# Final LSTM states turned by TensorE as two fp32r halves in PSUM instead of a GpSimd sum and a turn, and a new split of the normalisation

## The diff under test

`h_sum` and its semaphore go. A turn of one batch is now two matmuls with the state half as the stationary operand (read with a stride of B elements) and the fp32r identity as the moving one, which add in PSUM. TensorE waits for the final states itself. GpSimd normalises batches 2 and 3 of each chunk, ScalarE batches 0 and 1. GpSimd's loop has only the normalising left.

```diff
-            pe.wait_ge(hsum_out, c + 1)
+            wait_final_states(pe, c)
+            if c == 0:
+                pe.wait_ge(ident_r_made, 1)
+            turn_parts(c, gate_bank_of(x, I)).then_inc(hT_made, 1)
+
+        def turn_parts(c, target):
+
             for b in range(NB):
-                last = nc.tensor.transpose(gate_bank_of(x, I)[:, b * D:(b + 1) * D], h_sum[c % SLOTS][:, b, :], ident[:, :])
-            last.then_inc(hT_made, 1)
+                rows = target[:, b * D:(b + 1) * D]
+                nc.tensor.matmul(rows, H_hi[:, :, c * NB + b], ident_r[:, :], start=True, stop=False)
+                last = nc.tensor.matmul(rows, H_lo[:, :, c * NB + b], ident_r[:, :], start=False, stop=True)
+            return last
...
-        POOL1 = slice(3, NB)
-        BY_ACT = range(0, 3)
+        POOL1 = slice(2, NB)
+        BY_ACT = range(0, 2)
...
-            def sum_of_halves(c):
-                k = c % SLOTS
-                wait_final_states(pool, c)
-                need(pool, hT_made, c + 1 - SLOTS)
-                nc.gpsimd.tensor_tensor(h_sum[k][:, :, :].rearrange("p b t -> p t b"), H_hi[:, :, batches_of(c)].bitcast(F32),
-                                        H_lo[:, :, batches_of(c)].bitcast(F32), ALU.add).then_inc(hsum_out, 1)
...
             for c in range(EARLY):
-                sum_of_halves(c)
-            for c in range(EARLY):
-                if c == EARLY // 2:
-                    for ahead in range(SLOTS):
-                        sum_of_halves(EARLY + ahead)
                 early_rstd(pool, c, c % RING)
                 normalise(c)
-            for j in range(EARLY + LN_END, CHUNKS + LN_END):
-                if j < CHUNKS:
-                    sum_of_halves(j)
-                normalise(j - LN_END)
+            for c in range(EARLY, CHUNKS):
+                normalise(c)
...
                 if c is not None:
                     k = c % SLOTS
-                    pe.wait_ge(hsum_out, c + 1)
+                    wait_final_states(pe, c)
                     need(pe, res_out, c + 1 - SLOTS)
-                    for b in range(NB):
-                        last = nc.tensor.transpose(hT_bank[k][:, b * D:(b + 1) * D], h_sum[k][:, b, :], ident[:, :])
-                    last.then_inc(hT_made, 1)
+                    turn_parts(c, hT_bank[k]).then_inc(hT_made, 1)
                 aggregate(j - AGG2)
```

More of the change, by code:

```diff
@@ L181, in build @@
         x1 = gnn2.tile("x1", [128, B, D])
-        h_sum = [gnn2.tile(f"h_sum{k}", [128, NB, T]) for k in range(SLOTS)]
         res = [gnn2.tile(f"res{k}", [128, NB, D]) for k in range(RING)]
@@ L233, in build @@
         ident_r_made, x1_hi_out, x1_lo_out = sem("ident_r_made"), sem("x1_hi_out"), sem("x1_lo_out")
-        hsum_out, hT_made, res_out = sem("hsum_out"), sem("hT_made"), sem("res_out")
+        hT_made, res_out = sem("hT_made"), sem("res_out")
         half_made, early_var_out, early_rstd_out = sem("half_made"), sem("early_var_out"), sem("early_rstd_out")
```

## What the kernel has to compute

```python
x = _layernorm(x + _L0_gnn_ref(x, adj, ...), axis=-1)      # L0: two graph layers, four LSTMs
x = _layernorm(x + _L1_gnn_ref(x, adj, ...), axis=-1)      # L1:
    agg = jnp.einsum('nm,bmd->bnd', A_hat, features)
    h = jax.nn.relu(_batchnorm(agg.reshape(-1, d) @ W1.T + b1, g1, be1))
    out = _batchnorm(h @ W2.T + b2, g2, be2)
```

## Baseline

| what | before |
|---|---|
| median of 3 runs | 423.45 us (423.28 to 423.62) |
| profiled execution, its own time | 423.68 us |
| its span in the trace | 421.5 us |
| TensorE busy | 401.2 us (95%) |
| VectorE busy | 346.7 us (82%) |
| ScalarE busy | 299.7 us (71%) |
| GpSimd busy | 118.4 us (28%) |
| `h_sum` on GpSimd, 16 times | 21.5 us, 1351 ns each |
| normalising on ScalarE, x3 of one chunk | 1.25 us |
| normalising on GpSimd, subtract and multiply of one batch | 0.40 us and 0.40 us |

### One profiled run, no edit

One profiled execution on the slowest core, in us unless ns is written; L12 is line 12 of the kernel. 1 busy time (PEld: TensorE's weight loads), 2 busy tenths in 40 slices (PEclk: granted clock), 3 DMA queues, 4 the chain that ended last, 5 costly groups with the idle time before them and its releaser, 6 DMA issues.

```text
span 421.5 us, 5910 instructions
## 1 busy us (share of the span) xinstructions
PE 401.2 (95%) x1927; PEld 312.0 (74%) x1927; DVE 346.7 (82%) x790; ACT 299.7 (71%) x559; POOL 118.4 (28%) x203
## 2 busy tenths in 40 slices
PE   8999999999999999999999999999988999999971
PEld 7788888877878889999998788877865665344651
DVE  2549998899979779788786677799996999898897
ACT  3467676678669567586765555853688999896497
POOL 1645400000000000000000000043784786599582
PEclk9999999999999999999999999999999999999997
DMA  6323210000100000000000000001101220000045
GB/s 186 126 95 102 75 51 0 2 0 2 50 1 2 0 0 2 0 2 1 2 0 0 2 0 0 2 0 50 52 8 50 95 79 23 0 1 2 17 184 199
DMA packets 9037, 15.39 MB, mean 37 GB/s; under 512 B 1200, under 2 KB 2608, under 8 KB 9008
## 3 DMA queue, kind: packets, MB, share of 16 engines
q1 hardware_dynamic: 7488, 12.48, 9.1%
q0 software_dynamic: 656, 2.10, 1.5%
q10 hardware_dynamic: 864, 0.46, 0.4%
HBM read 10.83 MB, written 4.19 MB: 36 GB/s over the span
## 4 chain that ended last, share of the span: by engine, by line
PE 65%; DVE 19%; ACT 9%; issue 4%; DMA 1%; POOL 1%; ACTq 0%; DVEq 0%; POOLq 0%
PE bank L564 8%; PE bank L566 8%; PE bank L565 8%; PE bank L986 6%; PE bank L576 5%; PE bank L578 5%; PE bank L577 5%; ACT normed L797 3%; PE bank L365 3%; PE bank L356 3%; PE bank L351 3%; DVE st L755 3%; PE bank L345 3%; ACT gate L619 3%; DVE bst L1168 2%
## 5 line engine op out<-in xcount | busy, mean ns | idle before, releaser
L619 ACT ACTIVATE gate<-bank,gate_bias 128x512 f32<-128x512 f32 (+1 forms) x182 | 114.7, 669 | 50.7 <-PE bank L578 50.7
L888 POOL TENSOR_TENSOR h_sum<-H_hi,H_lo 128x512 f32<-128x512 f32 x16 | 21.5, 1351 | 232.8 <-DVE H_lo L683 225.5
L564 PE MATMUL bank<-H_hi,w_hi 128*128 128x512 f32 (+1 forms) x182 | 71.0, 390 | 1.9 <-DVE res L1153 0.9
L566 PE MATMUL bank<-H_hi,w_lo 128*128 128x512 f32 (+1 forms) x182 | 70.5, 388 | 0.0
L565 PE MATMUL bank<-H_lo,w_hi 128*128 128x512 f32 (+1 forms) x182 | 70.5, 387 | 0.0
L651 DVE TENSOR_TENSOR cell_in<-gate,gate 128x512 f32<-128x512 f32 (+1 forms) x32 | 21.5, 671 | 34.2 <-ACT gate L619 34.2
L576 PE MATMUL bank<-state_hi,w_hi 128*128 128x512 f32 (+1 forms) x128 | 49.0, 383 | 0.1
L578 PE MATMUL bank<-state_hi,w_lo 128*128 128x512 f32 (+1 forms) x128 | 48.8, 381 | 0.0
L577 PE MATMUL bank<-state_lo,w_hi 128*128 128x512 f32 (+1 forms) x128 | 48.7, 381 | 0.0
L625 ACT ACTIVATE cell_tanh<-cell 128x512 f32<-128x512 f32 (+1 forms) x50 | 30.6, 612 | 19.2 <-DVE cell L661 17.7
L564 PEld LDWEIGHTS bank<-H_hi,w_hi 128*128 128x128 f32 x182 | 34.2, 188 | 9.6 <-issue 2.0
(11 more groups left out here) (132 smaller groups left out, 876.3 us busy)
## 6 DMA issues: line engine op xcount, KB each, us to landing
xr<-in_x_dram SPq DMA_DIRECT2D x16, 256.0 KB, 2.7
xs<-in_x_dram SPq DMA_DIRECT2D x15, 256.0 KB, 2.7
out_dram<-normed SPq DMA_DIRECT2D x15, 256.0 KB, 2.0
w_nat<-in_Wih_dram POOLq DMA_DIRECT2D x4, 256.0 KB, 3.1
w_nat<-in_Whh_dram POOLq DMA_DIRECT2D x3, 256.0 KB, 3.2
xs<-in_x_dram ACTq DMA_DIRECT2D x4, 64.0 KB, 2.8
w1T<-in_W_dram POOLq DMA_DIRECT2D x1, 128.0 KB, 2.7
w2T<-in_W_dram POOLq DMA_DIRECT2D x1, 128.0 KB, 3.0
```

The source lines that it names most:

```text
L564: nc.tensor.matmul(ps, w_hi[p - 1][0][:, g, :], in_hi, start=True, stop=False)
L566: last = nc.tensor.matmul(ps, w_lo[p - 1][0][:, g, :], in_hi, start=False, stop=step == 0)
L619: nc.scalar.activation(gate[x][g][:, 0:n], gate_bank_of(x, g)[:, 0:n], FUNCS[g], bias=gate_bias[:, j:j + 1]).then_inc(gates_out[x], 1)
```

## Timing with the edit

Slower: a run takes 3.1% more time than it did.

The changed kernel takes 436.50 us (436.34 to 436.81, 4 runs) against 423.51 us before (423.28 to 423.62): slower, ratio 1.0306 with a 95% interval of 1.0293 to 1.0320. The profiled execution has a span of 434.5 us against 421.5 us.

The account below looks back on a forecast made before the run. TensorE, without slack in the second network's first pass, was taken to bound the kernel; 4.8 + 1.8 us for turns less 1.5, 1.2 and 1 us of gains gave about +3 us: 426.5 us, range 420.5 to 438.5.

Parts of the forecast that it names:

- What bounds the stage: First pass of the second network: TensorE busy 3.00 of 3 us, no slack, so work it gets lengthens the steady stretch.
- What ScalarE and GpSimd are relieved of: Steady stretch: 1.3 us a chunk leaving GpSimd and 0.4 us leaving ScalarE gain little; the chain runs through VectorE.
- The price of a turning matmul: Each fp32r matmul of 128 columns on TensorE: 0.11 us likeliest, so a turn costs 0.88 instead of 0.44 us.
- The bad case near 439 us: Narrow fp32r matmul no faster than the 512-column one, 0.21 to 0.24 us: a turn costs 1.3 us more than before.
- The rest of the sum: All terms with matmuls at 0.11 us: 4.8 + 1.8 - 1.5 - 1.2 - 1 = about +3 us.
- the 1.8 us that I had for these turns: Four early turns inside the last LSTM pair, where TensorE is nearly full too: they lose 1.8 us.
- the 1.5 us for a VectorE operation: VectorE operation stretched to 1.66 us beside the sum goes back to 0.7: gain about 1.5 us where the LSTM waits.
- 4.8 us for the turns: First pass of the second network: some 11 chunks lose 0.44 us each, 4.8 us.
- 1.2 for the sum on GpSimd: The sum of 1.24 us on the chain at the ramp goes: gain 1.2 us.
- 1 for a shorter ScalarE: ScalarE, shorter by 0.4 us a chunk, ends ramp and tail perhaps 1 us sooner, less GpSimd's second batch.
- the 3.7 us of gains: The gains set against the longer turns: 1.5 us VectorE operation, 1.2 us sum at the ramp, 1 us shorter ScalarE.
- The early turns: Four turns inside the last LSTM pair, TensorE nearly full: they lose 1.8 us in all.

## Looking back

### Why the prediction was wrong

I forecast 426.5 us, a range of 420.5 to 438.5 us, and a 67% chance of slower. The direction was right and the range held the time, but the growth was 13.0 us and not 3.

- **What bounds the stage: right.** I had said that TensorE has no slack in the first pass of the second network, where twelve of the sixteen chunks are turned, and that added work there lengthens it. The cycle of a chunk went from 3.05 to 4.26 us, and VectorE's busy time in 3 us fell from 2.96 to 1.93 us.
- **What ScalarE and GpSimd are relieved of gains little in the steady stretch: right as far as it was tested.** With the old split of the normalisation (ScalarE three batches) in the changed kernel, the time was 436.7 us. TensorE is full there, so this doesn't say what the split is worth where turns are cheap.
- **The price of a turning matmul: wrong, and the step that failed.** A turn of one batch is now two fp32r matmuls of 128 columns with the state halves as the stationary operand, which is loaded into TensorE as weights. I had taken 0.11 us for each from the aggregation's 128-column matmuls, whose stationary operand has adjacent columns. It was 0.22 us. **The main cause of the measured outcome is the load of a stationary operand whose columns lie 256 bytes apart: 313 ns a load instead of 192 ns, a start every 0.22 us instead of every 0.11 us.** With adjacent columns and nothing else changed (they are other states than the chunk's, so the turn as a computation is left out) the kernel took 425.7 us, so 10.8 of the 13.0 us are this. With a small tile in place of the states, columns 8 bytes apart took 426.4 us and columns 16 bytes apart 438.1 us. The diff shows the stride, and I put its cost at nothing without a reason.
- **The bad case near 439 us: right in size, wrong in cause.** I had put it down to the narrow moving operand in fp32r. That my range reached as far as 436.5 us rests on this case, and so on luck. With adjacent columns the same narrow matmuls start 0.11 us apart, and with the stride kept and 256 moving columns they start 0.22 us apart. The width has no part in it.
- **The rest of the sum: good within 1 us, its parts less so.** With the price at 0.11 us, as assumed, I had reckoned +3 us; the kernel with adjacent columns is that case and took 2.1 us more than the kernel beside it. There the stretch with the four early turns, up to the first aggregation, grew by 0.3 us (31.47 to 31.81), which is the 1.8 us that I had for these turns less the 1.5 us for a VectorE operation that the sum on GpSimd had stretched. The first pass behind it grew by 1.3 us (49.17 to 50.46), where I had 4.8 us for the turns, less 1.2 for the sum on GpSimd and 1 for a shorter ScalarE, 2.6 us. TensorE's idle time fell by 3.6 us (20.3 to 16.7), close to the 3.7 us of gains that I had added up, but its waits for ScalarE's normalising alone fell from 2.7 to 0.5 us, where I had 1 us, and its wait for the sum on GpSimd had been 0.4 us, where I had 1.2. Which of the two, the sum that went or the new split, ended ScalarE's waits, no run separates.
- **The early turns: mis-sized with it.** I had the four turns inside the last LSTM pair at 0.44 us more each; eight starts of 0.22 us instead of four of 0.11 us are 1.76 - 0.44 = 1.32 us each by the starts. Their stretch grew by 3.3 us in the changed kernel, against 0.3 us with adjacent columns.

The sum on GpSimd had done two things: it added the halves, and it laid the columns side by side for the load, at no cost that shows. Its 512 elements were read four adjacent ones at a time, 256 bytes from four to four, and written 512 bytes apart, and took 1.28 us (median), where another of its two-operand instructions with 512 adjacent elements, the subtraction that makes `x1_lo`, took 1.27 us. Both in the source line's view of the kernel before:

```profile
L888 POOL TENSOR_TENSOR h_sum<-H_hi,H_lo x16: 1262/1276/1712, 273.7 to 346.9; 128x512 f32<-128x512 f32 x16
```

```profile
L906 POOL TENSOR_TENSOR x_lo<-x,x_hi x16: 1265/1272/1281, 356.1 to 389.5; 128x512 fp32r<-128x512 f32 x16
```

The change took away the first on purpose and the second unseen.

The Trainium skill says in SBUF — State Buffer, in its paragraph on SBUF "cachelines" (16 bytes), that an access which crosses to a new line pays a penalty and that two hits a line are needed to absorb the latency. This case agrees: two fp32r columns a line loaded in 196 ns, one a line in 329 ns. The same paragraph of the Trainium skill gives a free stride of 4 fp32 elements; here 4 elements already cost in full, and the measurement decides. TensorE: Matmul & The Clock Gate of the Trainium skill, in the section on LDWEIGHTS, puts a load in ns at its columns divided by 1.2, an estimate of 107 ns for 128. The adjacent columns agree by their starts, 0.11 us apart, though one load lasts 192 ns in the trace; the strided ones, at 0.22 us, don't.

A correct kernel that keeps the two halves and lays their columns side by side wasn't tried. The float32 transposes of the strided halves, which compute the same, took 428.6 us, better than the change and still slower than before.

### What to carry to other kernels

Before an intermediate copy or sum is cut out ahead of TensorE, look at the layout it leaves behind: an operand that is loaded as weights should have its columns adjacent or, in 4-byte elements, at most 8 bytes apart. With narrow moving operands (here up to 256 columns) the load sets the pace of a matmul, so take its price from a row with the same stride as well as the same type and width. Where an engine is full, count the instructions that move onto it first; what is relieved elsewhere is worth only the waits it ends, here some 4 us against 17.6 us more work on TensorE.

### What the runs showed that I had not expected

- An fp32r weight load of 128 columns has a step in its price: 192 ns adjacent, 196 ns at 8 bytes, 329 ns at 16 bytes, 313 ns at 256 bytes.
- The same stride costs a float32 transpose less: 256 ns a load and 0.145 us from start to start, against 0.22 us in fp32r.
- An fp32r matmul of 128 moving columns is not slow: 0.11 us from start to start.
